# Plain attention: projection, rotation halves and ScalarE's output copy put in another order within a slot

**Trace summary.** The page is one execution under the profiler, slowest core; times in us unless marked ns, Lnnn a source line. Parts: engine busy times, 40 slices in busy tenths (PEclk is TensorE's granted clock), DMA queues, the critical chain, the costliest instruction groups (busy, mean ns, idle before and its releaser), DMA issues. The chain is left out here.

```text
span 712.0 us, 18781 instructions
## 1 busy us (share of the span) xinstructions
PE 624.4 (88%) x6069; PEld 540.9 (76%) x6069; DVE 618.0 (87%) x1916; ACT 554.9 (78%) x1500; POOL 508.0 (71%) x613
## 2 busy tenths in 40 slices
PE   2545699999999999999789999999999999984896
PEld 1333589999998999988678888888888888873465
DVE  4988789999999999998779999999999999985587
ACT  5971499898889999989667889898888888883741
POOL 2563668777777777887567888887888788773351
PEclk9756999999999999999999999999999999998999
DMA  8501201111111111110000000000000000000001
GB/s 312 172 7 38 17 20 37 30 32 32 33 37 32 32 32 32 31 34 29 24 23 10 8 10 8 9 10 9 9 10 9 8 9 9 9 9 31 1 21 39
DMA packets 36480, 22.55 MB, mean 32 GB/s; under 512 B 10912, under 2 KB 34592, under 8 KB 36128
## 3 DMA queue, kind: packets, MB, share of 16 engines
q1 hardware_dynamic: 36384, 21.35, 10.4%
HBM read 20.29 MB, written 1.05 MB: 30 GB/s over the span
## 5 line engine op out<-in xcount | busy, mean ns | idle before, releaser
L1604 DVE SCALAR_TENSOR_TENSOR rope_b<-ps,small,const 64x256 f32<-64x256 f32 x256 | 123.7, 483 | 8.2
L1832 POOL TENSOR_TENSOR rope_a<-rope_a,rope_b 128x512 f32<-128x512 f32 x64 | 81.3, 1270 | 38.7 <-DVE rope_b L1604 38.6
L1052 PE MATMUL ps<-hT,w_fqkv 128*128 128x256 f16 x768 | 94.3, 273 | 0.0
L1839 POOL TENSOR_TENSOR qkT<-rope_a,qkT 128x512 f16<-128x512 f32 x64 | 74.1, 1158 | 17.0 <-ACT qkT L1337 13.3
L1052 PEld LDWEIGHTS ps<-hT,w_fqkv 128*128 128x128 f16 x768 | 75.2, 98 | 8.0
L1008 PE MATMUL ps<-probT,vpair 128*128 128x128 f16 (+1 forms) x768 | 63.5, 232 | 7.0 <-DVE oT L1560 4.7
L1346 ACT ACTIVATE prob<-prob,neg_max 128x128 f32<-128x128 f32 (+1 forms) x128 | 57.2, 448 | 14.9 <-DVE neg_max L1617 13.9
L1600 DVE SCALAR_TENSOR_TENSOR rope_a<-ps,small,const 128x256 f32<-128x256 f32 x128 | 61.3, 479 | 8.1 <-PE ps L1052 8.1
L1265 ACT ACTIVATE prob<-prob,neg_max 128x192 f32<-128x192 f32 (+1 forms) x128 | 64.0, 502 | 3.4 <-DVE neg_max L1541 3.3
L1541 DVE CUSTOM_DVE_ANT_0 prob<-ps,mask,small 128x192 f32<-128x192 f32 (+1 forms) x128 | 56.7, 480 | 11.4 <-issue 10.9
L1790 POOL TENSOR_TENSOR rope_b<-rope_b,qk_raw 128x512 f32<-128x512 f32 x32 | 40.6, 1269 | 36.0 <-DVE qk_raw L1516 35.9
(11 more groups left out here) (243 smaller groups left out, 1811.0 us busy)
## 6 DMA issues: line engine op xcount, KB each, us to landing
w_fo<-in_L_xattn_wq SPq DMA_DIRECT2D x2, 1024.0 KB, 10.2
w_fo<-in_L_xattn_wo SPq DMA_DIRECT2D x2, 1024.0 KB, 5.6
piece<-in_L_ffn_wq SPq DMA_DIRECT2D x16, 128.0 KB, 2.1
piece<-in_L_ffn_wk SPq DMA_DIRECT2D x16, 128.0 KB, 2.2
piece<-in_L_ffn_wv SPq DMA_DIRECT2D x16, 128.0 KB, 2.2
piece<-in_L_ffn_wo SPq DMA_DIRECT2D x16, 128.0 KB, 2.1
piece<-in_L_ffn_we SPq DMA_DIRECT2D x32, 64.0 KB, 1.9
x<-in_x SPq DMA_DIRECT2D x2, 512.0 KB, 6.7
```

Of the source, the lines that this page charges most:

```text
L1052: last = nc.tensor.matmul(bank(j % 2, 256 * i, 256 * i + 256), m.w_fqkv[:, w, c, i, bass.ds(h * HD, HD)], hT[:, a, c, bass.ds(b * S, S)], ...
L1604: nc.vector.scalar_tensor_tensor(out=rope_b[to, j % 2, cols], in0=bank(j % 2)[of, cols], scalar=f_bias[of, i, h:h + 1], in1=sinT[of], op0= ...
L1832: nc.gpsimd.tensor_tensor(rope_a[:, j % 2], rope_a[:, j % 2], rope_b[:, j % 2], ALU.add).then_inc(f["rope"], 1)
L1839: nc.gpsimd.tensor_tensor(m.qkT[:, j % 2, 1], rope_a[:, j % 2], m.qkT[:, j % 2, 0], ALU.subtract).then_inc(f["qlo"], 1)
```

**Old kernel.**

| | us |
|---|---|
| median of 3 runs (712.04 to 713.32) | 713.1 |
| the profiled execution, its own time | 713.75 |
| its span, first to last instruction | 712.0 |
| TensorE busy | 624.4 (88%) |
| VectorE busy | 618.0 (87%) |
| ScalarE busy | 554.9 (78%) |
| GpSimd busy | 508.0 (71%) |
| rotation parts in the plain loop, VectorE (L1600, L1604) | 61.3 + 123.7 |
| one copy of values on ScalarE (L1328), one group sum (L1380) | 0.58, 0.57 |
| one layer norm step on ScalarE (L1304) | 0.55 |

**Reference program.**

```python
q = (h @ wq + bq).reshape(b, s, H, HD).transpose(0, 2, 1, 3)
k = (h @ wk + bk).reshape(b, s, H, HD).transpose(0, 2, 1, 3)
v = (h @ wv + bv).reshape(b, s, H, HD).transpose(0, 2, 1, 3)
...
q = q * cos + _rotate_half(q) * sin
k = k * cos + _rotate_half(k) * sin
scores = jnp.einsum('bhqd,bhkd->bhqk', q, k) / math.sqrt(HD)
scores = jnp.where(causal[None, None], scores, jnp.finfo(jnp.float32).min)
probs = jax.nn.softmax(scores.astype(jnp.float32), axis=-1).astype(q.dtype)
out = jnp.einsum('bhqk,bhkd->bhqd', probs, v)
out = out.transpose(0, 2, 1, 3).reshape(b, s, H * HD)
return out @ wo + bo
```

**Modification.** Within a slot of the plain loop TensorE's order becomes score, turn, projection of head k+4, attend, output projection, value projection. On VectorE the first rotation half of head k+4 moves from the start of slot k+1 to slot k, behind the reciprocal; the second half stays between row maximum and reciprocal. ScalarE makes the high half of q and k before it copies the transposed probabilities, and copies the output after it has normalised. The last slots of the cross attention and the hand-over are fitted to that.

```diff
--- before.py
+++ after.py
@@ -1123,16 +1123,16 @@
                     if not (last and j == 3):
                         f_score(n + (j + 1) // 4, (j + 1) % 4)
                     f_prob_turn(n, j)
+                    if not last:
+                        f_project(n + 1, j)
+                    f_attend(n, j)
                     if not (first and j == 0):
                         f_out_project(n - (j == 0), (j - 1) % 4)
-                    if not last:
-                        f_v_project(n + 1, j // 2, j % 2)
-                    f_attend(n, j)
                     for b in range(1, B):
                         if 4 * n + j == turn_slot[b]:
                             f_turn(b)
                     if not last:
-                        f_project(n + 1, j)
+                        f_v_project(n + 1, j // 2, j % 2)
 
             def slots(n):
                 more, beyond = n + 1 < N, n + 2 < N
@@ -1383,14 +1383,13 @@
                 for j in range(4):
                     if j == 0 or (j == 2 and not last):
                         f_v_copy(n + j // 2, (j // 2 + 1) % 2)
-                    f_prob_copy(n, j)
                     if not (last and j >= 2):
                         f_qk_hi(n + (j + 2) // 4, (j + 2) % 4)
+                    f_prob_copy(n, j)
                     if not (last and j == 3):
                         f_exponent(n + (j + 1) // 4, (j + 1) % 4)
+                        f_prob_norm(n + (j + 1) // 4, (j + 1) % 4)
                     f_out_hi(n, j)
-                    if not (last and j == 3):
-                        f_prob_norm(n + (j + 1) // 4, (j + 1) % 4)
                     if j == 0 and not first:
                         f_group_out(n - 1)
                     k = 4 * n + j
@@ -1437,13 +1436,14 @@
                         act.wait_ge(s_vec, 48)
                         f_hi(0, 0, 0)
                         f_hi(0, 0, 1)
-                    if n == N - 1 and j == 0:
+                    if n == N - 1 and j == 1:
                         f_qk_hi(0, 0)
                     if n == N - 1 and j in (1, 2):
                         f_inner(0, j - 1)
-                    if n == N - 1 and j in (0, 3):
-                        f_rows(1, j // 3)
+                    if n == N - 1 and j in (0, 2):
+                        f_rows(1, j // 2)
                     if n == N - 1 and j == 3:
+                        out_hi(n, 2)
                         f_qk_hi(0, 1)
                         f_v_copy(0, 0)
 
@@ -1461,7 +1461,6 @@
             prob_norm(0, 0)
             for n in range(N):
                 slots(n)
-            out_hi(N - 1, 2)
             f_exponent(0, 0)
             out_hi(N - 1, 3)
             f_prob_norm(0, 0)
@@ -1634,14 +1633,14 @@
 
             def f_slots(n, first, last):
                 for j in range(4):
-                    if not (last and j >= 1):
-                        f_rope(n + (j + 3) // 4, (j + 3) % 4, 0)
                     if not (last and j == 3):
                         f_row_max(n + (j + 1) // 4, (j + 1) % 4)
                     if not (last and j >= 1):
                         f_rope(n + (j + 3) // 4, (j + 3) % 4, 1)
                     if not (last and j == 3):
                         f_row_inv(n + (j + 1) // 4, (j + 1) % 4)
+                    if not last:
+                        f_rope(n + 1, j, 0)
                     f_out_lo(n, j)
                     if n == 1 and j % 2:
                         f_stats(3, j // 2)
@@ -1674,6 +1673,7 @@
                 if n == N - 1 and j == 2:
                     f_rope(0, 1, 1)
                 if n == N - 1 and j == 3:
+                    out_lo(n, 2)
                     f_rope(0, 2, 0)
 
             def slots(n):
@@ -1744,13 +1744,13 @@
             row_inv(0, 0)
             for n in range(N):
                 slots(n)
-            out_lo(N - 1, 2)
             dve.wait_ge(f_mask_set, 3)
             dve.wait_ge(s_vec, 48)
             f_row_max(0, 0)
             f_rope(0, 2, 1)
             out_lo(N - 1, 3)
             f_row_inv(0, 0)
+            f_rope(0, 3, 0)
             residual(N - 1)
             dve.wait_ge(s["x"], N)
             f_slots(0, True, False)
@@ -1909,10 +1909,10 @@
                         k_inv(n + 2)
                     if n == N - 2 and j == 0:
                         f_lo(0)
-                    if n == N - 1 and j == 0:
-                        f_rope_sum(0, 0)
                     if n == N - 1 and j == 1:
                         f_root(2)
+                        f_rope_sum(0, 0)
+                    if n == N - 1 and j == 2:
                         f_qk_lo(0, 0)
                     if n == N - 1 and j == 3:
                         f_rope_sum(0, 1)
```

**Effect.** The kernel now needs 2.3% less time.

The kernel took 697.28 us (median of 4 runs, 696.67 to 698.82) against 713.21 us before (712.04 to 715.2) on the same chip. The ratio is 0.9768 (95% interval 0.9745 to 0.9792), 15.9 us less. The profiled execution took 696.67 us, with a span of 694.9 us.

The account below looks back on a forecast made before the run. The prediction took VectorE's and TensorE's own work, 4.1 us a slot, plus a ring of waits as the bound. From 713.21 us, 62 slots x (4.36 - 4.19) = 10.5 us less gave 702.6 us, range 697.5 to 710.5.

Parts of the forecast that it names:

- The loop's floor is 4.1 us: Plain attention's loop: VectorE's and TensorE's own work keeps a slot at 4.1 us or more, as the change removes no work.
- The transposes' wait for the probabilities and the rotation's wait for the projection would nearly vanish: Plain loop: waits of 12.7 us (28 times) for ScalarE's normalised probabilities and 6.9 us (25 times) for projections should nearly vanish.
- Both the early projection and the rotation half behind the reciprocal open the ring: Plain loop: projection behind transposes and first rotation half behind reciprocal give two more steps of lead, freeing the row maximum.
- The new ring has over 1 us to spare over two slots: Plain loop: transposes, projection, rotation half, maximum, second half, reciprocal and normalising span two slots with over 1 us to spare.
- The slot shrinks from 4.36 to 4.19 us, 10.5 us in 62 slots: Plain loop: average slot of 4.36 us, from 274.5 us over 63 distances, falls to 4.19; 62 slots give 10.5 us less.
- The allowance of about 0.08 us a slot: Plain loop: slots with ScalarE's value copy, group sum or layer norm step may run late, so 4.19 us, floor 4.1.
- The hand-over between the two attentions changes by well under 1 us: Between cross attention and plain attention: the head's hand-over was to change by well under 1 us.
- ScalarE's late steps, as the strongest way to a slower kernel: Plain loop: late exponents delay VectorE's reciprocal, 0.3 us in 45 slots; about 4.41 us a slot, 716 us; slower 0.10.

**Why the prediction was right about the loop and wrong about the hand-over.**

**Main cause.** The loop (64 slots, one head each) was bound by a ring of waits across three engines, and the ring was there because the projection of q and k stood last in TensorE's slot. In the kernel before, the ring runs from one first rotation half that waited for its projection to the next that did:

```profile
521.43 0.48 DVE L1600 SCALAR_TENSOR_TENSOR rope_a<-ps,small,const 128x256 f32<-128x256 f32 x1 [0.32 <-PE ps L1052]
...
525.08 0.17 DVE L1626 RECIPROCAL inv_sum<-row_sum 128x2 f32<-128x2 f32 x1
...
525.28 0.80 ACT L1355 ACTIVATE prob<-prob,inv_sum 128x128 f32<-128x128 f32 x2 [0.28 <-DVE inv_sum L1626]
...
526.13 0.55 PE L1091 MATMUL ps<-const,prob 128*128 128x128 f32 x3 [0.15 <-ACT prob L1355]
...
528.48 1.47 PE L1052 MATMUL ps<-hT,w_fqkv 128*128 128x256 f16 x12
...
529.99 0.48 DVE L1600 SCALAR_TENSOR_TENSOR rope_a<-ps,small,const 128x256 f32<-128x256 f32 x1 [0.26 <-PE ps L1052]
```

The steps are: to the reciprocal 3.65 us on VectorE, to the normalising 0.20, to the transposes 0.85, to the projection at the end of TensorE's slot 2.35, to the next rotation half 1.51. That is 8.56 us for two slots, 4.28 us each, while VectorE's own work is 4.10 and TensorE's 4.09. The new order cuts the step of 2.35 us to 0.32.

A kernel with only the hand-over between the two attentions changed took 710.6 us, with 4.329 us a slot. With TensorE's new order added to it, VectorE and ScalarE still in their old orders in the loop, it took 699.5 us, with 4.123 us a slot (before: 713.7 us and 4.312; ratio 0.980, 0.979 to 0.982). So TensorE's order makes all of the loop's gain of 11 us that can be measured. That order also puts the output projection and the value projection behind the multiplication with the values, and the projection of q and k was not moved by itself. The traces leave little to these other moves: the multiplication with the values starts 1.64 us behind the transposes before (521.72 and 523.36 us) and 1.63 us after (511.29 and 512.92 us), and the other two only start later.

**The prediction's steps, one by one.**

- *The loop's floor is 4.1 us, as VectorE and TensorE are both nearly full.* Right: after the change the distances between reciprocals are 4.11 to 4.21 us in 56 of 62 slots (of the others four are longer, 4.45 to 4.89 us, three of these with layer norm statistics on VectorE, and the last two, without a projection, are shorter), and TensorE shows as busy for all of the 170 us from 430 to 600 us.
- *The transposes' wait for the probabilities and the rotation's wait for the projection would nearly vanish.* Right: 12.7 us (430 to 650 us) fell to 1.6 us (430 to 630 us), and 6.9 us to nothing.
- *Both the early projection and the rotation half behind the reciprocal open the ring.* Half right: TensorE's order alone brings the slot to 4.123 us, and with VectorE's new order added it is 4.128 us. In the loop the moved rotation half gives nothing that can be measured.
- *The new ring has over 1 us to spare over two slots.* Right as an estimate: the normalising ends 0.60 us ahead of the transposes (510.69 and 511.29 us), and the projection ends 0.82 us ahead of the rotation half that reads it (513.08 and 513.90 us), 1.42 us together.
- *The slot shrinks from 4.36 to 4.19 us, 10.5 us in 62 slots.* The difference was nearly right, the two ends of it were not. The average of 4.36 us took in the loop's first slot, which lasted 7.12 us in the kernel before; the 62 slots behind it took 4.312 us. The allowance of about 0.08 us a slot for ScalarE's copies, group sums and layer norm steps was too much: the new slot is 4.135 us. Both errors are about 0.05 us a slot and by luck cancel, so the 62 slots gave 11.0 us, close to the 10.5 forecast.
- *The hand-over between the two attentions changes by well under 1 us.* This is the step that failed. From the cross attention's last slots to the loop's second reciprocal the kernel took 26.8 us before and 23.2 us after, 3.5 us less. With the hand-over's edits alone in the old loop 2.4 of them came (the kernel took 710.6 us against 713.7, ratio 0.995, 0.993 to 0.997), and the early rotation half of the fourth head gave 1.2 us. Before the change the cross attention's last multiplication with the values waited 1.18 us on TensorE for an output half that stood on VectorE behind a rotation half, and VectorE then waited 2.59 us for the last output projection. The loop's first slot of 7.12 us, 4.43 after, was hidden in the average of 4.36 us from which the prediction worked. With 3.5 in place of under 1 us, the forecast of 702.6 would have been near 699.
- *ScalarE's late steps, as the strongest way to a slower kernel.* They did not come to bear. ScalarE idles up to 0.64 us ahead of the normalising in a slot, a slot with a value copy (510.99 us, normalising at 514.01) included, so such a step is hidden. With ScalarE's old order put back the kernel took 697.6 us: the order of that engine makes no difference that can be measured.

The measured 697.3 us is 5.3 us less than the forecast and lies just below the range, which ended at 697.5. Of the 5.3 us, 3.5 are the hand-over's, 0.5 the 62 slots', and 0.9 were saved behind the loop's last reciprocal. The cause of these 0.9 is not known: that stretch took 67.8 us before, 67.7 with the hand-over alone, and 66.9 to 67.1 in the four kernels that change the order in the loop. The rest, 0.4, is less than the spread of the runs (696.7 to 698.8 us).

**What VectorE's order is worth depends on TensorE's.** With the new hand-over and VectorE's and ScalarE's new orders, but the projection still last on TensorE, the kernel took 783.5 us, 9.8% more than before (ratio 1.098, 1.096 to 1.100). The rotation half behind the reciprocal then waits for the projection of the same slot, the output's low half stands behind it, the next output projection waits for that half, and the next projection stands behind the output projection. The ring is 1.98 + 1.51 + 1.55 + 0.54 = 5.58 us and closes once a slot.

The Trainium skill, on the page "PSUM — Partial Sum Buffer", section "Engine vs sequencer instructions", says that the queues of ScalarE, VectorE and GpSimd are strict first in, first out, and that matmuls start and complete in program order. The trace agrees: in that kernel TensorE's output projection waited 1.3 us in every slot for an output half that stood on VectorE behind a rotation half, which itself had waited 1.36 us.

The Trainium skill's page "Perfetto Trace Analysis", section "Identifying the Most-Contended Engine", holds the share of matmul busy time to be a poor measure of the distance to the limit and prefers the share of the peak matmul rate that is reached and the share of weight-load time. The traces agree on matmul and weight loads: from 430 to 600 us the matmul share was 98% before and 100% after, while the share of weight loads went from 85% to 91% and the matmuls done from 1459 to 1530.

**What to carry to other kernels.**

When two engines are nearly full and slots alternate between a short and a long one (4.10 and 4.47 us here), follow the waits round until they close: the ring's length over the number of slots it spans is the slot's bound. Place what has a far-off reader (here a projection four heads ahead) directly behind the point where its operands are there, not at the end of the slot, and follow the path through every instruction that stands behind a waiting one, not only through the data. Cut a loop's first slots off before taking an average: one slot of 7.12 us stood for 2.7 us of the gain and belonged to the hand-over.

**What the runs showed of the hardware that was not expected.**

Steps on ScalarE follow one another sooner than their shown durations say. In the kernel after:

```profile
509.89 0.80 ACT L1355 ACTIVATE prob<-prob,inv_sum 128x128 f32<-128x128 f32 x2 [0.64 <-DVE inv_sum L1625]
...
510.60 0.45 ACT L1373 ACTIVATE oT<-ps,fcols 128x256 f16<-128x256 f32 x1
...
510.99 0.60 ACT L1328 ACTIVATE vpair<-ps 128x512 f32<-128x512 f32 x1
...
511.48 0.62 ACT L1337 ACTIVATE qkT<-rope_a 128x512 f16<-128x512 f32 x1
```

The normalising (0.80 us shown), the output's copy (0.45) and the value copy (0.60) add up to 1.85 us, but their starts and that of the next step are 0.71, 0.39 and 0.49 us apart, 1.59 us in all. A sum of single durations therefore overstates what ScalarE has to do in a slot; the busy time of a stretch does not, as it counts an overlap once (1.59 us from 509.89 to 511.48 us).
